# Second group's first expert values placed among the last steps of the first group's last tile, in other PSUM banks

## The chip, the cores and the metric

The kernel runs on one core of one Trainium2 chip. The time is device microseconds of one execution. Before the change three runs took 868.99 us in the median (867.04 to 873.53).

The engines are named as in the profile: PE is TensorE (PEld its weight loads), ACT is ScalarE, DVE is VectorE, POOL is GpSimd, SP is the engine that issues the transfers. PSUM, where PE puts its results, has eight banks, called 0 to 7 here; a bank holds 128 rows of 512 float32 values.

## The reference, cut to what matters

Two blocks, each followed by a layer normalisation: a linear attention block over 4 x 1024 tokens of 128 features (`_L0_attn_ref`), and a mixture of 1024 reachable tiny experts (`_L0_ffn_ref`). The change lies in the second block. For each token, and each of 8 heads, it picks the 16 best experts by two key scores, weights the expert's first-layer value with a softmax of the scores, and sums the second-layer rows:

```python
wd = table_down[indices]
wu = table_up[indices]
h = jnp.einsum('bnd,bnhkd->bnhk', xn, wd)
h = jax.nn.gelu(h, approximate=False) * jax.nn.softmax(scores, axis=-1)
out = jnp.einsum('bnhk,bnhkd->bnd', h, wu)
```

The index of an expert is `ix * 32 + iy` with `ix`, `iy` below 32, so that only 1024 experts can be reached. The kernel therefore gathers nothing: it computes `gelu(xn . table_down)` for all 1024 experts and all tokens (the "hidden values"), builds a 1024-wide row of softmax weights for each token that is zero for the experts that were not picked, multiplies the two and multiplies with `table_up`.

## The kernel before, in words

The attention block and the preparation of the expert block take the first part of the program. Then the 4096 tokens are worked through in 32 tiles of 128 tokens, in two groups of 16 tiles (`GROUPS`, `TG`); the hidden values of only one group fit in on-chip memory, in `hidden`. So each group has two stages:

- The **hidden stage**: the group's 2048 tokens are 4 chunks of 512 (`CG` = 4), the 1024 experts are 8 blocks of 128 (`EB` = 8), so there are 32 blocks. PE computes a block with three matmuls of 512 columns (L692 to L694), because the float32 operands are split in two halves, into one of four banks named by `HB[grp]`. ACT applies Gelu to the bank and writes `hidden` (L968). PE waits before each block for the Gelu that last used its bank (`hid_done`), ACT waits for the third matmul (`hid_full`). POOL makes the split operands `xn_hi` and `xn_lo` of a chunk (L389, L391) in two buffers, so it waits until the chunk two before is done on PE.
- The **tile stage**: one pass per tile (`tile` on each engine). For 12 steps (6 heads, two halves of the experts) PE spreads the tile's scores over 512 experts into the bank ring 0, 1, 2 (`a_fill`, L717), ACT makes a penalty for those below the cut (`a_cut`, L985), PE adds it (`a_penalty`, L723), ACT takes the exponential (`a_weight`, L992), and PE transposes and sums the result into bank 5 (first half) or 6 (second half) (`a_turn`, L527). DVE and POOL do two further heads through bank 4 (`d_fill`, L524; `d_cut`, L1347; `products`, L458; `add_heads`, L467), and PE adds them to banks 5 and 6 (`d_turn`). Bank 3 serves the transposition of the scores (`turn_parts`, `parts_out`), bank 7 the new scores and the tile's output. DVE multiplies banks 5 and 6 with `hidden` (`times_hidden`, L1354), PE multiplies with `up` into bank 7 (`outputs`, L759: 16 matmuls in the trace, and one transposition that adds the residual), and the layer normalisation follows: DVE's `moments`, `variance`, `add_eps` (L1359, L1364, L1368), POOL's `rsqrt` (L472, L474), ACT's `normalise` (L1010), which reads bank 7 and raises `res_ok`; then SP stores the tile.

The tiles overlap: while tile t is at its 12 steps, tile t-1 is finished and tile t+1 is prepared. In each group the first two and the last two tiles are written out, the twelve between are a loop of two tiles with six passes.

Each engine carries out its own list in the order written; the engines wait for each other through named semaphores. There is no planner. Between the groups the lists stand as follows. PE ends tile 15 (the last of the first group) with the last `a_turn`, `d_turn(t, 1)` and `outputs`, then waits for `res_ok` of tile 15 (L812) and starts the second group's hidden stage, a loop of two passes with two chunks each (L685). ACT ends with the last `a_weight`, `normalise` of tiles 14 and 15, loads the function table for Gelu (L964) and enters its loop over the chunks (L965). POOL does `rsqrt` of tile 15 and then the splits of chunks 6 and 7 (those of chunks 4 and 5 stand inside tiles 14 and 15). After the hidden stage ACT loads the table for exponentials (L970), and tile 16 begins with `a_cut` and `a_penalty`; its first two `a_fill` stand already in tile 15 and hold banks 0 and 1 through the hidden stage.

Of the kernel before, what the change touches and what calls it, by code (L numbers as in the profile page):

```python
# [27 lines left out]
ACT = mybir.ActivationFunctionType  # L28
# [10 lines left out]
CH = 512  # L39
CHUNKS = T // CH  # L40
TILES = T // P
GROUPS = 2
TG = TILES // GROUPS
CG = CHUNKS // GROUPS
# [10 lines left out]
EB = NEXP // P  # L55
# [4 lines left out]
NA, ND = len(A_HEADS), len(D_HEADS)  # L60
# [4 lines left out]
BIG = 2.0 ** 60  # L65
LOOP_ALIGN = 40

HB = ((1, 2, 4, 5), (4, 5, 6, 7))
RING = 3
AHEAD = 3  # L70
LOWEST = -3.0e38
# [60 lines left out]
def program(nc, a, out):  # L132
    with ExitStack() as ctx:
        def sb(name, shape, dt=F32):
            return ctx.enter_context(nc.sbuf_tensor(name, shape, dt))

        def sem(name):
            return ctx.enter_context(nc.semaphore(name))

        ps = ctx.enter_context(nc.psum_tensor("ps", [P, 8, 512], F32))  # L140
# [26 lines left out]
        down_hi, down_lo = (sb(f"down_{k}", [P, EB, P], F32R) for k in ("hi", "lo"))  # L167
        taps_hi, taps_lo = (sb(f"taps_{k}", [P, TAPS, P], F32R) for k in ("hi", "lo"))
        w1_hi, w1_lo = (sb(f"w1_{k}", [P, MLPB, P], F32R) for k in ("hi", "lo"))
        xn_hi, xn_lo = ([sb(f"xn_{k}{p}", [P, CH], F32R) for p in range(2)] for k in ("hi", "lo"))  # L170
# [14 lines left out]
        hidden = arena[:, 0:EB * TG * P].rearrange("p (b t) -> p b t", b=EB)  # L185
# [37 lines left out]
        def wk(n):  # L223
# [35 lines left out]
        S = {n: sem(n) for n in (  # L259

            "w_in", "wq_in", "late_in", "x_in0", "x_in1", "x_in2", "x_in3", "ident_ok", "pool_const", "pool_step",
            "dve_step", "dve_setup", "setup_pe", "setup_act", "act_vec", "phi0_ok", "x_turned", "xT_done", "fence",
            "passed", "cand_ok",

            "y_full", "sq_done", "var_full", "var_ln", "rs_done", "norm_done", "vT_turned", "v_done",

            "phi_q_full", "phi_k_full", "phi_q_done", "phi_k_done", "qmat_ok", "s_full", "neg_ok", "alpha_ok",
# [24 lines left out]
        def fence(eng, n):  # L292

            eng.drain().then_inc(S["fence"], 1)
            eng.wait_ge(S["fence"], ENGINES * n)
# [224 lines left out]
        def _(pe):  # L520
            mm = nc.tensor.matmul
# [46 lines left out]
            with pe.Fori(0, B) as i:  # L568
                for n, (p, j) in enumerate(units):
                    c = i * 2 + p  # L570
# [16 lines left out]
            with pe.Fori(0, B // 2) as i:  # L587
# [24 lines left out]
                for p in range(2):  # L612
                    b = i * 2 + p
                    pe.wait_ge(S["pks_done"], b + 1)
                    for n in range(8):
                        ins = mm(ps[:, 4 * p + 2, 0:P], pks_tok[p][:, n, :], vrow[:, bass.ds((b * 8 + n) * E, E)],
                                 start=(n == 0), stop=(n == 7))
# [3 lines left out]
            for b in range(B):  # L621
                p = b % 2
# [12 lines left out]
            with pe.Fori(0, B // 2) as i:  # L635
                for k in range(5):
                    if k < 4:
                        pe.wait_ge(S["a_done"], i * 4 + k + 1)
                        pe.wait_ge(S["att_lo_ok"], i * 2 + k // 2 + 1)
                        for n in range(TAPS):  # L640
# [4 lines left out]
                                     stop=(n == TAPS - 1))  # L645
# [7 lines left out]
            with pe.Fori(0, B) as i:  # L653
                for p in range(2):
                    c = i * 2 + p
                    pe.wait_ge(S["a_lo_ok"], c + 1)
                    for m in range(MLPB):
# [5 lines left out]
                           stop=True).then_inc(S["m_full"], 1)  # L663
# [17 lines left out]
                    one(ps[:, 4 + k, :], ones_m[:, :], sq[k]).then_inc(S["len_full"], 1)  # L681
            fence(pe, STAGES)

            def hidden_values(grp, pairs):
                with pe.Fori(grp * CG // 2 + pairs[0], grp * CG // 2 + pairs[1]) as i:  # L685
                    for p in range(2):
                        c = i * 2 + p
                        pe.wait_ge(S["xn_lo_ok"], c + 1)
                        for n in range(EB):
                            pe.wait_ge(S["hid_done"], c * EB + n + 1)  # L690
                            bank = ps[:, HB[grp][n % len(HB[grp])], :]
                            mm(bank, down_hi[:, n, :], xn_hi[p][:, :], start=True, stop=False)  # L692
                            mm(bank, down_hi[:, n, :], xn_lo[p][:, :], start=False, stop=False)  # L693
                            mm(bank, down_lo[:, n, :], xn_hi[p][:, :], start=False, stop=True).then_inc(S["hid_full"], 1)  # L694


            def scores(t, q, half):
# [49 lines left out]
            def d_turn(t, hf):  # L747
                pe.wait_ge(S["d_sum"], 2 * t + hf + 1)
                sum_up(wgt[hf * ND], hf, False, True).then_inc(S["d_turned"], 1)

            def outputs(t, q, part, scored):

                n4 = EB // 4
                if part == 0:
                    pe.wait_ge(S["ct_used"], 2 * t + 2)
                    pe.wait_ge(S["sim_evac"], scored)
                    need(pe, S["res_ok"], t)
                for n in range(n4 * part, n4 * part + n4):
                    mm(ps[:, 7, 0:P], ztT[q][:, n, :], up[:, n, :], start=(n == 0), stop=False, skip_group_check=True)  # L759
                if part == 3:  # L760
                    pe.wait_ge(S[f"x2_in{q}"], 8 * (t - q) + 16)
                    turn(ps[:, 7, 0:P], x2_tile[q], ident[:, :], start=False, stop=True).then_inc(S["out_mm"], 1)
# [32 lines left out]
            for grp in range(GROUPS):  # L795
                t0 = grp * TG
                if not grp:
                    for half in range(2):
                        scores(0, 0, half)
                    pe.wait_ge(S["sim_evac"], 1)  # L800
                    for half in range(2):
                        scores(1, 1, half)
                    hidden_values(0, (0, 1))
                    pe.wait_ge(S["split_ok"], 1)
                    turn_parts(0, 0)
                    hidden_values(0, (1, CG // 2))
                    pe.wait_ge(S["sp_evac"], 1)
                    turn_parts(0, 1)
                else:
                    pe.wait_ge(S["d_cut"], 2 * ND * t0)  # L810
                    pe.wait_ge(S["ct_used"], 2 * t0)
                    pe.wait_ge(S["res_ok"], t0)  # L812
                    hidden_values(grp, (0, CG // 2))
                pe.wait_ge(S["hid_done"], len(HB[0]) + (grp + 1) * CG * EB)
                if not grp:
                    for n in range(2):
                        a_fill(0, 0, n)
                tile(t0, 0, True)
                tile(t0 + 1, 1, False)
                with pe.Fori(t0 // 2 + 1, (t0 + TG) // 2 - 1) as i:  # L820
                    for p in range(2):
                        tile(i * 2 + p, p, False)
                for p in range(2):
                    tile(t0 + TG - 2 + p, p, False)
                t = t0 + TG - 1
                a_turn(t, 1, 2 * NA - 1)
                d_turn(t, 1)
                for part in range(4):
                    outputs(t, 1, part, min(t + 3, TILES))


        @block.scalar
        def _(act):
            f = nc.scalar.activation
# [5 lines left out]
            for name, credit in (("var_ln", 2), ("v_done", 2), ("phi_q_done", 2),  # L840
                                 ("m_done", MLPB), ("u_done", 2), ("hid_done", len(HB[0]))):
                act.sem_inc(S[name], credit)
# [27 lines left out]
            with act.Fori(0, B) as i:  # L870
# [11 lines left out]
                for p in range(2):  # L882
                    c = i * 2 + p
# [25 lines left out]
            for b in range(B):  # L909
                p = b % 2  # L910
# [21 lines left out]
            with act.Fori(0, B) as i:  # L932
                for p in range(2):
                    c = i * 2 + p
# [27 lines left out]

            def hidden_values(grp):
                act.preload_act_table_set("gelu_and_others")  # L964
                with act.Fori(grp * CG, (grp + 1) * CG) as c:  # L965
                    for n in range(EB):
                        act.wait_ge(S["hid_full"], c * EB + n + 1)
                        f(hidden[:, n, bass.ds((c - grp * CG) * CH, CH)],  # L968
                          ps[:, HB[grp][n % len(HB[grp])], :], ACT.Gelu).then_inc(S["hid_done"], 1)
                act.preload_act_table_set("natural_log_exp_and_others")  # L970
# [36 lines left out]
            def normalise(t, q):  # L1007
                act.wait_ge(S["rstd_ok"], t + 1)
                need(act, S[f"stored{q}"], 8 * (t - q))
                f(res[q], ps[:, 7, 0:P], ACT.Identity, bias=shift_out[q], scale=rstd[q]).then_inc(S["res_ok"], 1)  # L1010
# [22 lines left out]
            for grp in range(GROUPS):  # L1033
                t0 = grp * TG
                if not grp:
                    scores_out(0, 0)
                    scores_out(1, 1)
                else:
                    act.wait_ge(S["ct_used"], 2 * t0)
                hidden_values(grp)  # L1040
                if not grp:
                    gap_exp(0)
                    log_sum(0)
                    factors(0)
                tile(t0, 0, True)
                tile(t0 + 1, 1, False, True)
                with act.Fori(t0 // 2 + 1, (t0 + TG) // 2 - 1) as i:
                    for p in range(2):
                        tile(i * 2 + p, p, False)
                for p in range(2):  # L1050
                    tile(t0 + TG - 2 + p, p, False)
                a_weight(t0 + TG - 1, 1, 2 * NA - 1)
                normalise(t0 + TG - 2, 0)
                normalise(t0 + TG - 1, 1)


        @block.vector
        def _(dve):
# [311 lines left out]
            def tile(t, q, first, t0):  # L1370
# [35 lines left out]
                if first:  # L1406
                    dve.wait_ge(S["hid_done"], len(HB[0]) + (t0 // TG + 1) * CG * EB)
                times_hidden(t, q, 0, t0)
# [75 lines left out]
```

## Time and profile before

| what | value |
|---|---|
| three runs, median (lowest to highest) | 868.99 us (867.04 to 873.53) |
| the profiled execution, its own time | 867.64 us |
| its span, first to last instruction | 865.9 us |
| busy: PE, ACT, DVE, POOL (share of the span) | 92%, 81%, 74%, 43% |
| hidden stage of the first group, in the 40 slices | slices 13 and 14 (about 271 to 295 us) |
| hidden stage of the second group | slices 27 and 28 (about 570 to 595 us) |
| mean granted TensorE clock | 0.982 of full speed |

The profiled execution takes 1.74 us more than its span; what lies around the span is the start and the end of the program. The page splits the span in 40 slices of 21.6 us; around 570 us the row of DVE falls from 9 to 1 and 3 and that of ACT to 5. A granted clock of 1.00 is TensorE's full 2.4 GHz, 0.50 is 1.2 GHz.

### The profile page before, as it was taken

The page shows a single profiled execution, that of the slowest core. Times are in us where ns is not written, and L with a number is a line of the kernel's source. Part 1 is how long each engine was busy: PE and PEld are TensorE (multiplying, and loading weights), DVE is VectorE, ACT ScalarE, POOL GpSimd, SP SyncE. Part 2 cuts the span into 40 slices and gives each one's busy share as a digit, 9 for nine tenths or more (in the row PEclk, how much of TensorE's full clock was granted, in tenths as well). Part 3 has the DMA queues.
Part 4 walks back from the last instruction along what each step waited for, and adds up shares of the span by engine and source line. Part 5 has one row for each costly group of instructions (what it writes and reads, how often), then busy time and mean ns, then how long its engine had stood idle before and what let it go on. Part 6 is the DMA issues. An engine that isn't in the chain of part 4 may idle for free.

```text
span 865.9 us, 19041 instructions
## 1 busy us (share of the span) xinstructions
PE 795.6 (92%) x4467; PEld 612.2 (71%) x4531; DVE 638.3 (74%) x3425; ACT 703.3 (81%) x1239; POOL 371.3 (43%) x441
## 2 busy tenths in 40 slices
PE   5896899989856899999999999988999999999997
PEld 5332555756425678888888888866788888888885
DVE  3466566872066299999999999913999999999982
ACT  3885463454596899999999999959999999999995
POOL 0100005413121365565665656613556566565552
PEclk9998999999998999999999999989999999999999
DMA  8000000000000000000000000000000000000000
GB/s 217 1 0 0 0 1 0 0 1 0 0 0 16 1 7 11 14 15 9 9 18 9 9 18 10 11 13 6 2 15 16 9 9 18 9 9 18 6 7 14
DMA packets 23192, 11.43 MB, mean 13 GB/s; under 512 B 2396, under 2 KB 23024, under 8 KB 23152
## 3 DMA queue, kind: packets, MB, share of 16 engines
q1 hardware_dynamic: 23152, 10.98, 4.6%
q8 instruction: 15, 0.25, 0.1%
q14 instruction: 25, 0.20, 0.1%
HBM read 4.68 MB, written 2.10 MB: 8 GB/s over the span
## 4 chain that ended last, share of the span: by engine, by line
PE 81%; ACT 8%; DVE 5%; issue 3%; DMA 1%; SPq 1%; POOL 0%; DVEq 0%; ACTq 0%; POOLq 0%
PE ps L527 25%; PE ps L524 15%; PE ps L717 11%; PE ps L723 8%; PE ps L759 6%; PE ps L668 3%; PE ps L692 2%; PE ps L693 2%; PE ps L694 2%; ACT arena L877 1%; ACT arena L881 1%; PE ps L642 1%; PE ps L644 1%; PE ps L643 1%; DVE arena L1125 1%
## 5 line engine op out<-in xcount | busy, mean ns | idle before, releaser
L527 PE MATMUL ps<-ident,arena 128*128 128x128 f32 x1933 | 294.7, 275 | 8.7 <-DMA arena<-in_x 8.4
L527 PEld LDWEIGHTS ps<-ident,arena 128*128 128x128 f32 x1933 | 243.0, 142 | 50.5 <-issue 7.8
L992 ACT ACTIVATE arena<-ps,arena 128x512 f32<-128x512 f32 x384 | 277.3, 722 | 0.9 <-PE ps L723 0.8
L985 ACT ACTIVATE arena<-ps,arena 128x512 bf16<-128x512 f32 x384 | 274.9, 716 | 1.6 <-PE ps L717 0.9
L717 PE MATMUL ps<-sel,att_lo 128*128 128x512 f32 x384 | 190.7, 497 | 1.6 <-ACT arena L992 1.2
L458 POOL TENSOR_TENSOR arena<-arena 128x512 f32<-128x512 f32 x128 | 131.8, 1052 | 104.8 <-DVE arena L1279 100.2
L1347 DVE SCALAR_TENSOR_TENSOR arena<-ps,arena 128x512 f32<-128x512 f32 x128 | 95.7, 748 | 48.8 <-PE ps L524 48.3
L467 POOL TENSOR_TENSOR arena<-arena 128x512 f32<-128x512 f32 x64 | 81.9, 1280 | 102.1 <-DVE arena L1347 102.1
L723 PE MATMUL ps<-arena,neg_ident 128*128 128x512 bf16 x320 | 122.0, 381 | 1.6 <-ACT arena L985 1.6
L717 PEld LDWEIGHTS ps<-sel,att_lo 128*128 128x128 f32 x384 | 72.9, 190 | 18.6 <-ACT arena L992 13.3
L759 PEld LDWEIGHTS ps<-up,arena 128*128 128x128 f32 x512 | 76.1, 191 | 8.3 <-DVE arena L1354 2.0
L759 PE MATMUL ps<-up,arena 128*128 128x128 f32 x512 | 76.9, 275 | 1.6 <-DVE arena L1354 1.6
L524 PE MATMUL ps<-sel,att_lo 128*128 128x512 f32 x128 | 72.0, 563 | 6.3 <-ACT arena L985 6.3
L1258 DVE MAX8 arena<-arena 128x8 f32<-128x32 f32 x512 | 62.9, 177 | 5.3 <-ACT arena L978 5.0
L1354 DVE TENSOR_TENSOR arena<-ps,arena 128x512 f32<-128x512 f32 x64 | 43.7, 683 | 14.7 <-PE ps L527 14.4
L404 POOL CAST att_hi<-arena 128x1028 fp32r<-128x1028 f32 x4 | 4.2, 1048 | 114.4 <-DVE arena L1186 102.5
L1292 DVE MATCH_REPLACE8 arena<-arena 128x66 f32<-128x66 f32 x256 | 50.7, 212 | 0.0
L524 PE MATMUL ps<-keymat,arena 128*128 128x256 f32 x128 | 41.4, 410 | 9.2 <-DMA arena<-xnT 6.1
L723 PEld LDWEIGHTS ps<-arena,neg_ident 128*128 128x128 bf16 x384 | 37.5, 98 | 14.3 <-ACT arena L985 7.5
L1340 DVE CAST att_lo<-ps 128x512 fp32r<-128x512 f32 x64 | 43.9, 685 | 4.9 <-PE ps L527 1.8
L524 PE MATMUL ps<-arena,mean_m 128*128 128x512 f32 x80 | 40.2, 629 | 6.5 <-ACT arena L947 6.5
L968 ACT ACTIVATE arena<-ps 128x512 f32 x64 | 38.0, 600 | 8.3 <-PE ps L694 3.9
(185 smaller groups left out, 1395.5 us busy)
## 6 DMA issues: line engine op xcount, KB each, us to landing
arena<-in_x SPq DMA_DIRECT2D x4, 512.0 KB, 6.3
arena<-xnT SPq DMA_DIRECT2D x32, 64.0 KB, 1.9
arena<-x2T SPq DMA_DIRECT2D x32, 64.0 KB, 1.8
out<-arena SPq DMA_DIRECT2D x32, 64.0 KB, 1.6
arena<-in_table_down SPq DMA_DIRECT2D x1, 512.0 KB
arena<-in_ffn_wq SPq DMA_DIRECT2D x1, 512.0 KB, 7.2
w<-in_W SPq DMA_DIRECT2D x2, 256.0 KB, 5.5
up<-in_table_up SPq DMA_DIRECT2D x1, 512.0 KB, 6.1
```

Source lines behind the costliest of these rows:

```text
L458: g.tensor_tensor(wgt[k].rearrange("p (i j) -> p i j", j=KEYS), euv[:, d, 0, hf * HI:(hf + 1) * HI].unsqueeze(2).broadcast_to([P, HI, KEYS ...
L467: g.tensor_tensor(wgt[hf * ND], wgt[hf * ND], wgt[hf * ND + 1], ALU.add).then_inc(S["d_sum"], 1)
L524: return mm(dst, lhsT, rhs, start=True, stop=True)
L527: return mm(dst, src, idn, is_transpose=True, start=start, stop=stop, skip_group_check=True)
L717: mm(ps[:, n % RING, :], splitT[q][:, h, :], sel[:, hf * HALF:(hf + 1) * HALF], start=True, stop=False, skip_group_check=True).then_inc(S[ ...
L723: mm(ps[:, n % RING, :], neg_ident[:, :], pen[n % 2], start=False, stop=True, skip_group_check=True).then_inc(S["a_acc"], 1)
L759: mm(ps[:, 7, 0:P], ztT[q][:, n, :], up[:, n, :], start=(n == 0), stop=False, skip_group_check=True)
L985: f(pen[n % 2], ps[:, n % RING, :], ACT.Relu, bias=cutb[q][:, h:h + 1], scale=-BIG).then_inc(S["a_pen"], 1)
L992: f(mexp[n % 2], ps[:, n % RING, :], ACT.Exp, bias=nbias[q][:, h:h + 1]).then_inc(S["a_exp"], 1)
L1258: ins = v.max(top[q][:, h, s, 0:8], sim[q][:, h, s, :])
L1292: heads(lambda h: v.match_replace(out=cand2[:, h, :], in_to_replace=best[:, h, 0:8], in_values=cand[:, h, :], imm_value=LOWEST))
L1347: v.scalar_tensor_tensor(out=wgt[k], in0=ps[:, 4, :], scalar=tau[q][:, h:h + 1], in1=wgt[k], op0=ALU.is_ge, op1=ALU.mult).then_inc(S["d_cu ...
```

## The change

The first chunk of the second group's hidden values (8 blocks, chunk 4), and after it the other chunks, are placed among the last steps of tile 15. To this end the second group's banks are 2, 3, 4 and 5 (before: 4, 5, 6, 7): bank 2 is free after the last `a_weight` of tile 15, bank 3 after the last `parts_out` of tile 16, bank 4 after the last `d_cut` of tile 15, bank 5 after its first `times_hidden`. Banks 6 and 7 stay with tile 15's end. DVE, POOL and SP keep their lists.

```diff
-HB = ((1, 2, 4, 5), (4, 5, 6, 7))
+HB = ((1, 2, 4, 5), (2, 3, 4, 5))
...
+            def next_hidden(grp, t):
+
+                c = grp * CG
+                pe.wait_ge(S["xn_lo_ok"], c + 1)
+                pe.wait_ge(S["sp_evac"], 2 * t + 4)
+                pe.wait_ge(S["d_cut"], 2 * ND * (t + 1))
+                for n in range(3):
+                    hidden_block(grp, c, 0, n)
+                d_turn(t, 1)
+                pe.wait_ge(S["ct_used"], 2 * t + 1)
+                for n in range(3, EB):
+                    hidden_block(grp, c, 0, n)
+                for part in range(4):
+                    outputs(t, 1, part, min(t + 3, TILES))
+                pe.wait_ge(S["xn_lo_ok"], c + 2)
+                for n in range(EB):
+                    hidden_block(grp, c + 1, 1, n)
+                hidden_values(grp, (1, CG // 2))
...
                 else:
-                    pe.wait_ge(S["d_cut"], 2 * ND * t0)
-                    pe.wait_ge(S["ct_used"], 2 * t0)
                     pe.wait_ge(S["res_ok"], t0)
-                    hidden_values(grp, (0, CG // 2))
...
                 a_turn(t, 1, 2 * NA - 1)
-                d_turn(t, 1)
-                for part in range(4):
-                    outputs(t, 1, part, min(t + 3, TILES))
+                if grp + 1 < GROUPS:
+                    next_hidden(grp + 1, t)
+                else:
+                    d_turn(t, 1)
+                    for part in range(4):
+                        outputs(t, 1, part, TILES)
...
                 act.preload_act_table_set("gelu_and_others")
-                with act.Fori(grp * CG, (grp + 1) * CG) as c:
+                first = grp * CG
+                if grp:
+                    for n in range(EB):
+                        act.wait_ge(S["hid_full"], first * EB + n + 1)
+                        f(hidden[:, n, 0:CH], ps[:, HB[grp][n % len(HB[grp])], :], ACT.Gelu).then_inc(S["hid_done"], 1)
+                    normalise(grp * TG - 1, 1)
+                    act.wait_ge(S["ct_used"], 2 * grp * TG)
+                    first += 1
+                with act.Fori(first, (grp + 1) * CG) as c:
...
-                else:
-                    act.wait_ge(S["ct_used"], 2 * t0)
                 hidden_values(grp)
...
                 normalise(t0 + TG - 2, 0)
-                normalise(t0 + TG - 1, 1)
+                if grp + 1 == GROUPS:
+                    normalise(t0 + TG - 1, 1)
```

`hidden_block` is the body of the old inner loop (one wait for `hid_done`, three matmuls), now a function of its own.

PE's list at the end of tile 15, before. L527 with `a_exp` is the last `a_turn`, L527 with `d_sum` is `d_turn`, L759 is `outputs`, L692 to L694 a block of hidden values.

```order
L527 MATMUL ps<-ident,arena 128x128 [waits a_exp]
L527 MATMUL ps<-ident,arena 128x128 x3
L527 MATMUL ps<-ident,arena 128x128 [waits d_sum]
L527 MATMUL ps<-ident,arena 128x128 x3
L759 MATMUL ps<-up,arena 128x128 [waits res_ok,sim_evac,ct_used]
L759 MATMUL ps<-up,arena 128x128 x7
L527 MATMUL ps<-ident,arena 128x128 [waits x2_in1]
L685 UNCONDITIONAL_BRANCH [waits res_ok,ct_used,d_cut]
L685 ISA
L690 ISA [waits xn_lo_ok]
L692 MATMUL ps<-xn_hi0,down_hi 128x512 [waits hid_done]
```

The same place in the changed list, where L687 to L689 are the three matmuls of a block and L781 is `outputs`; five blocks stand between `d_turn` and `outputs`, of which the first is shown.

```order
L527 MATMUL ps<-ident,arena 128x128 [waits a_exp]
L527 MATMUL ps<-ident,arena 128x128 x3
L687 MATMUL ps<-xn_hi0,down_hi 128x512 [waits d_cut,hid_done,sp_evac,xn_lo_ok]
...
L527 MATMUL ps<-ident,arena 128x128 [waits d_sum]
L527 MATMUL ps<-ident,arena 128x128 x3
L687 MATMUL ps<-xn_hi0,down_hi 128x512 [waits hid_done,ct_used]
...
L781 MATMUL ps<-up,arena 128x128 [waits res_ok,sim_evac,ct_used]
L781 MATMUL ps<-up,arena 128x128 x7
L527 MATMUL ps<-ident,arena 128x128 [waits x2_in1]
L687 MATMUL ps<-xn_hi1,down_hi 128x512 [waits hid_done,xn_lo_ok]
```

The eight blocks of chunk 4 moved ahead of `outputs`, three of them ahead of `d_turn`, and the wait for `res_ok` no longer stands between `outputs` and chunk 5.

ACT's list at the same place, before (L1010 is `normalise`):

```order
L992 ACTIVATE arena<-ps,arena 128x512 [waits a_turned,a_acc]
L1010 ACTIVATE arena<-ps,arena 128x128 [waits stored0,rstd_ok]
L1010 ACTIVATE arena<-ps,arena 128x128 [waits stored1,rstd_ok]
L964 ACT_TABLE_LOAD [waits ct_used]
L965 UNCONDITIONAL_BRANCH
```

And in the changed list, where L1040 is `normalise` and L991 the Gelu of chunk 4:

```order
L1022 ACTIVATE arena<-ps,arena 128x512 [waits a_turned,a_acc]
L1040 ACTIVATE arena<-ps,arena 128x128 [waits stored0,rstd_ok]
L986 ACT_TABLE_LOAD
L991 ACTIVATE arena<-ps 128x512 [waits hid_full] x8
L1040 ACTIVATE arena<-ps,arena 128x128 [waits stored1,rstd_ok]
L995 UNCONDITIONAL_BRANCH [waits ct_used]
```

The table load and eight Gelus moved ahead of tile 15's `normalise`; the other 24 Gelus stand behind it.

## Rows read from the trace of the kernel before

**Rows 1.** The page: the span, and the group of the Gelus (busy, mean ns).
```profile
span 865.9 us, 19041 instructions
L968 ACT ACTIVATE arena<-ps 128x512 f32 x64 | 38.0, 600 | 8.3 <-PE ps L694 3.9
```

**Rows 2.** PE's waits from 560 to 600 us: engine, line, waited for, us, times, longest.
```profile
PE ps L524 <- ACT arena L985: 3.0, 1, 3.0
PE ps L692 <- ACT arena L1010: 2.9, 1, 2.9
PE ps L759 <- DVE arena L1354: 0.8, 1, 0.8
```

**Rows 3.** The chain of waits in order of time: start us, us, what.
```profile
562.33 1.45 PE ps L527 x12
563.80 0.70 DVE arena L1354
564.55 2.05 PE ps L759 x16
566.75 0.31 DVE arena L1359
...
568.69 0.47 ACT arena L1010
569.15 0.43 issue
```

**Rows 4.** Stretches: us, PE busy (count), PEld, DVE, ACT, POOL, granted clock, DMA.
```profile
569.59:575.60 6.01, 6.01 (x14) 4.75 (x15) 0.00 (x0) 3.06 (x5) 0.00 (x0) 0.50 0.05 14
575.60:594.47 18.87, 18.87 (x83) 15.23 (x82) 0.00 (x0) 16.35 (x28) 5.83 (x6) 1.00 0.00 0
594.47:597.46 2.99, 0.00 (x0) 0.13 (x2) 0.00 (x0) 2.88 (x5) 0.00 (x0) 1.00 0.00 0
```

**Rows 5.** Timeline, ACT at the change of group: start us, us, engine, line, tile.
```profile
562.52 0.45 ACT L1010 ACTIVATE arena<-ps,arena 128x128 f32<-128x128 f32 x1
...
569.16 1.28 ACT L964 ACT_TABLE_LOAD   x1
```

**Rows 6.** Timeline, POOL's split of chunk 6, in brackets its wait before.
```profile
578.29 0.61 POOL L389 CAST xn_hi<-xnT 128x512 fp32r<-128x512 f32 x1 [9.63 <-PE ps L694]
...
578.99 1.29 POOL L391 TENSOR_TENSOR xn_lo<-xnT,xn_hi 128x512 fp32r<-128x512 f32 x1
```

**Rows 7.** Timeline, first and last of five ACT instructions back to back in tile 16.
```profile
598.34 0.68 ACT L985 ACTIVATE arena<-ps,arena 128x512 bf16<-128x512 f32 x1
...
600.62 0.71 ACT L985 ACTIVATE arena<-ps,arena 128x512 bf16<-128x512 f32 x1
```

**Rows 8.** Start of tile 0: PE's first matmul after its wait, and two stretches as in rows 4.
```profile
298.50 0.58 PE L524 MATMUL ps<-sel,att_lo 128*128 128x512 f32 x1 [3.30 <-ACT arena L985]
299.00:300.00 1.00, 1.00 (x4) 0.49 (x3) 0.88 (x4) 1.00 (x2) 0.96 (x1) 0.58 0.00 0
300.00:302.00 2.00, 2.00 (x9) 1.58 (x8) 1.82 (x15) 1.57 (x4) 0.07 (x1) 0.50 0.00 0
```

**Rows 9.** Timeline, the first `a_cut` of tiles 0, 1, 2, 14, 16, 17, 18 and 30.
```profile
297.73 0.67 ACT L985 ACTIVATE arena<-ps,arena 128x512 bf16<-128x512 f32 x1
314.41 0.70 ACT L985 ACTIVATE arena<-ps,arena 128x512 bf16<-128x512 f32 x1
330.55 0.70 ACT L985 ACTIVATE arena<-ps,arena 128x512 bf16<-128x512 f32 x1
527.91 0.70 ACT L985 ACTIVATE arena<-ps,arena 128x512 bf16<-128x512 f32 x1
596.50 0.69 ACT L985 ACTIVATE arena<-ps,arena 128x512 bf16<-128x512 f32 x1
612.19 0.70 ACT L985 ACTIVATE arena<-ps,arena 128x512 bf16<-128x512 f32 x1
628.25 0.70 ACT L985 ACTIVATE arena<-ps,arena 128x512 bf16<-128x512 f32 x1
825.25 0.70 ACT L985 ACTIVATE arena<-ps,arena 128x512 bf16<-128x512 f32 x1
```

**Rows 10.** DMA queues: the only one with packets from 360 to 530 us; instruction packets, 530 to 600 us.
```profile
q1 hardware_dynamic: 4320, 1.97, 4.0%
...
q8 instruction: 3, 0.05, 0.3%
```

More of the change, by code:

```diff
@@ L682, in _, with hidden_block @@
             fence(pe, STAGES)
+            def hidden_block(grp, c, p, n):
+                pe.wait_ge(S["hid_done"], c * EB + n + 1)
+                bank = ps[:, HB[grp][n % len(HB[grp])], :]
+                mm(bank, down_hi[:, n, :], xn_hi[p][:, :], start=True, stop=False)
+                mm(bank, down_hi[:, n, :], xn_lo[p][:, :], start=False, stop=False)
+                mm(bank, down_lo[:, n, :], xn_hi[p][:, :], start=False, stop=True).then_inc(S["hid_full"], 1)
             def hidden_values(grp, pairs):
@@ L689, in hidden_values @@
                         for n in range(EB):
[L690 to L694, printed above, removed]
+                            hidden_block(grp, c, p, n)
+            def next_hidden(grp, t):
[15 more added lines that the diff above has]
+                hidden_values(grp, (1, CG // 2))
             def scores(t, q, half):
```

## The prediction

> **What bounds the kernel now.** I read the page first, then the chain of waits around the change of group, then the stretches with the granted clock, then the timelines of PE, ACT and POOL there, and last the tile times of both groups. The change touches one place, the passage from tile 15 to tile 16, some 35 us of a span of 865.9 us [rows 1].
>
> In that passage PE is the engine that sets the end, and its work comes with three idle stretches [rows 2]: 0.8 us for DVE's last product, 2.9 us for ACT's `normalise` of tile 15, and 3.0 us after the hidden values. The chain shows the first two in order [rows 3]: the twelve transpositions end at 563.8, DVE's product takes until 564.55, `outputs` until 566.7, then DVE, POOL and ACT normalise tile 15, one after the other, until 569.15, and 0.43 us later PE starts the hidden values at 569.59. From 563.80 to there are 5.79 us, of which PE works 2.2.
>
> The idle stretch has a second price. In the first 6.01 us of the hidden values the granted clock is 0.50, that is 1.2 GHz, and the 14 matmuls there take 0.43 us each; in the 18.87 us after that it is 1.00, 2.4 GHz, and 83 matmuls take 0.227 each [rows 4]. A block of three is 0.682 us at full clock, 32 blocks 21.83; they took 24.88 (569.59 to 594.47). So the low clock cost 3.05 us. The engine had been idle 2.9 us before.
>
> At full clock ACT is not the limit: one Gelu takes 0.60 us [rows 1], and five ACT instructions of the same size, 0.68 to 0.71 us long, start 0.57 apart (598.34 to 600.62 in four steps) [rows 7]. After the last block, ACT's last Gelu, its table load and the first `a_cut` leave PE idle for 2.99 us [rows 4].
>
> **The change, part by part.** *PE work moved.* No matmul is added or removed. From the end of the last `a_turn` on PE has, in both kernels, four transpositions (a third of 1.45 us: 0.48), 17 instructions of `outputs` (564.55 to 566.75: 2.2), and 32 blocks. In the new order, at full clock, that is 0.48 + 2.2 + 21.83 = 24.5 us from 563.80 - 0.48 = 563.32, so to 587.8, if nothing stalls. Before, it ended at 594.47.
>
> *Does something stall the first eight blocks?* The new waits ahead of block 0 are for work that is over: the split of chunk 5, the later one, was made in tile 15 ahead of `add_heads`, and `d_cut` and `parts_out` of that tile are DVE work ahead of the product that released `outputs` before. I cost them at nothing; the cover is some microseconds of slack. ACT is the nearer one. Its `normalise` of tile 14 ends at 562.97, then come 1.28 us of table load [rows 5], so the first Gelu can start at 564.25 and end at 564.85. PE needs that bank again for block 4, after three blocks, `d_turn` and one more block: 563.32 + 4 x 0.68 + 0.48 = 566.5. So the table load is hidden. `d_turn` lands three blocks later (2.05 us), DVE's product then ends about 566.6 instead of 564.5, and `outputs` asks for it only after block 7, at 563.32 + 8 x 0.682 + 0.48 = 569.26. Hidden, with 2.6 us to spare.
>
> *The new wait.* ACT now holds `normalise` of tile 15 between the Gelus of chunks 4 and 5, so the Gelus queue behind DVE and POOL. `outputs` runs 569.26 to 571.4; from the start of `outputs` to the start of `normalise` the chain took 4.14 us (564.55 to 568.69) [rows 3], so it starts at 573.4 and, with 0.47, ends at 573.9. Meanwhile PE fills its four banks: 571.4 + 4 x 0.682 = 574.2. Block 12 needs the first Gelu of chunk 5, done at 573.9 + 0.6 = 574.5. PE stalls 0.3 us. Bounds: 0, and 1.3 if the chain takes 1 us more than it did. I take 0.3.
>
> *ACT behind PE.* ACT leaves that point four banks behind. With a pitch of 0.57 (two of the same kind, back to back) its 24th Gelu starts at 573.9 + 23 x 0.57 = 587.0, before PE's last block is done at 588.1: caught up, nothing lost. With 0.68, the pitch it has when it follows PE, it starts at 589.5, and 1.3 us are lost. I take the first, since rows 7 show ACT with its input waiting; the range keeps 1.3.
>
> *POOL, SP.* POOL's split of chunk 6 takes 2 us (0.61 and 1.29) [rows 6] and stands behind `rsqrt`, so it ends about 575.6; PE wants chunk 6 after four more blocks, at 577.2. That of chunk 7 follows block 15 by 2 us and is wanted eight blocks later. The store of tile 15 goes 4.7 us later, and two loads queue behind it on SP, for tiles 17 and later, wanted a whole tile afterwards. Nothing on the path.
>
> *Sum.* PE ends the hidden values at 587.8 + 0.3 = 588.1 instead of 594.47: 6.3 us earlier (2.9 + 0.8 idle and 3.05 low clock go, 0.3 comes, the rest is rounding). Tile 16 then starts with the same 3 us of ACT work ahead.
>
> *The clock after that wait.* Three PE idle stretches of about 3 us stand around the two hidden stages. After 2.9 us [rows 2] and after 3.30 us at the start of tile 0 [rows 8] the clock went to 0.50; after 2.99 us at the start of tile 16 it stayed 1.00 [rows 4]. The last one remains in the new kernel, at another moment. Two of three: I take a fall as the likelier. Its price: tile 0 with the low clock took 314.41 - 297.73 = 16.68 us, tile 16 without 15.69 [rows 9], so 1.0 us. Bounds: 0 and, for a stretch twice as long, 2.0.
>
> The profiled execution took 867.64 us. 867.64 - 6.3 + 1.0 = **862.3**. The three runs have a median 1.35 us above it and reach from 0.6 below to 5.9 above, so I move the forecast up a little within that: 862.6, 0.7% below the median.
>
> **Rivals.**
> - *No fall at tile 16* (one of three stretches shows it): 861.3. Chance 0.25.
> - *ACT stays behind* with a pitch near 0.68: PE's banks empty late, tile 16 starts 1.3 us later, 863.6 with the fall. For it: the Gelus in the loop wait on a register value. Against: rows 7. Chance 0.15.
> - *The low clock comes anyway* somewhere in the new passage, between the blocks and `outputs` or after the stall: 3.05 us are not saved, 865.4. Against: the low stretch of before followed 2.9 us without one matmul, and here the longest gap is a tenth of that. Chance 0.08.
> - *The second group's tile loop gets slower*, which ends on the other side. PE's program has 30 rows more ahead of that loop, so the loop lies elsewhere in instruction memory. If each of its six passes then had to wait for its instructions: the three larger instruction packets from 530 to 600 us took 0.3% of 16 engines for 70 us [rows 10], about 1.1 us each; one such wait a pass is 6.7 us, 862.3 + 6.7 = 869.0, slower than the profiled run. It decides from 0.9 us a pass. Against it: twelve tiles took 197.36 us in the first group's loop (330.55 to 527.91) and 197.00 in the second's (628.25 to 825.25) [rows 9], two copies at different places, and in the first no instruction packet moved [rows 10]. Chance 0.04. The Trainium skill, "Runtime: NRT & Kernel Launch", section "Instruction fetch mechanics", has the rule that speaks for it: a taken branch whose target lies outside the part of the program then held on chip waits for a fetch. By that rule a loop that no longer fits would pay in every pass; the trace shows a loop that pays in none.
> - *Nothing is gained*, because the new waits hold PE as long as the old: about 868. Chance 0.03.
>
> The forecast itself has 0.45.
>
> **Numbers.** 862.6 us; the range 860.2 to 867.0 takes in 861.3 less 0.6 of run scatter and a little for a smaller stall, the backlog, the low clock in the hidden stage, and the median's 1.35 on top; it leaves out the loop and the lost change, and the far ends of the scatter. One per cent, 8.7 us, is about what a measurement of this kernel can tell from no change. A gain beyond it needs no fall at tile 16, no stall, and a before at its median: 0.12. Slower by over 1% needs more than two instruction waits a pass: 0.03. Within: 0.85.
>
> **What would show it.** In the changed profile: no idle stretch over 1 us on PE between 562 and 588, clock 1.00 there, chunk 4's table load beside PE's first blocks, a single wait of PE of some 0.3 us for the first Gelu of chunk 5, the hidden values over 6 us earlier, ACT's last Gelu within 0.8 us of PE's last block, tile 16 at 15.7 or 16.7 us. A wait of PE for ACT growing through chunks 5 to 7 would mean the backlog; a clock of 0.50 between 565 and 588 would take half the gain; loop tiles of the second group off 16.4 us would mean the program's place matters.

## The result and the profile after

The changed kernel takes 863.76 us in the median of 17 runs (861.76 to 868.62); the kernel before, in 17 runs of the same series, 871.6 us (867.04 to 874.49). The ratio is 0.9928, with a 95% interval of 0.9907 to 0.9949: 4 to 8 us less, clear of no change, and under 1%. The forecast was 862.6 us. The medians lie 7.8 us apart, more than the 6.3 us that the profiles show below at the change of group; the interval takes in both, and no profile shows where the rest comes from.

The page of the changed kernel (span; busy us, share and instructions of PE; the granted clock in 40 slices):

```profile
span 865.4 us, 19054 instructions
PE 801.6 (93%) x4531; PEld 611.7 (71%) x4531; DVE 638.8 (74%) x3425; ACT 703.0 (81%) x1239; POOL 371.3 (43%) x441
PEclk9999999999977999999999999999999999999999
```

The span is only 0.5 us shorter than that of before [rows 1], although the medians lie 7.8 us apart. So the first question to such a pair of profiles is where the rest went. The first `a_cut` of tiles 0, 1, 15, 16, 17, 18 and 30 in the changed kernel (L1015 there), and that of tile 15 before:

```profile
303.56 0.67 ACT L1015 ACTIVATE arena<-ps,arena 128x512 bf16<-128x512 f32 x1
320.36 0.70 ACT L1015 ACTIVATE arena<-ps,arena 128x512 bf16<-128x512 f32 x1
551.06 0.70 ACT L1015 ACTIVATE arena<-ps,arena 128x512 bf16<-128x512 f32 x1
596.15 0.69 ACT L1015 ACTIVATE arena<-ps,arena 128x512 bf16<-128x512 f32 x1
611.83 0.70 ACT L1015 ACTIVATE arena<-ps,arena 128x512 bf16<-128x512 f32 x1
627.88 0.70 ACT L1015 ACTIVATE arena<-ps,arena 128x512 bf16<-128x512 f32 x1
824.74 0.70 ACT L1015 ACTIVATE arena<-ps,arena 128x512 bf16<-128x512 f32 x1
```
```profile
545.07 0.70 ACT L985 ACTIVATE arena<-ps,arena 128x512 bf16<-128x512 f32 x1
```

Tile 0 starts at 303.56 instead of 297.73 [rows 9]: this execution lost 5.83 us before the change's code is reached. From tile 15 to tile 16 it takes 45.09 us instead of 51.43: 6.34 us gained. From tile 18 to tile 30 the two take nearly the same (627.88 to 824.74 is 196.86 us, before 197.00). Without the early loss the profiled time of 867.14 us would be 861.3.

The early loss is low clock. Two stretches up to tile 0 of the execution before, then of that after (columns as in rows 4, the granted clock third from the end):

```profile
0.00:100.00 100.00, 76.98 (x244) 38.25 (x245) 51.75 (x95) 64.42 (x108) 6.12 (x17) 0.97 0.18 47
230.00:297.73 67.73, 46.14 (x152) 29.16 (x150) 31.17 (x136) 52.29 (x89) 12.96 (x14) 0.92 0.02 5
```
```profile
0.00:100.00 100.00, 77.33 (x238) 37.55 (x239) 49.59 (x90) 62.08 (x105) 6.11 (x17) 0.95 0.18 47
230.00:303.56 73.56, 53.23 (x158) 31.99 (x156) 31.37 (x136) 53.83 (x91) 12.94 (x14) 0.86 0.02 5
```

The kernels do not differ there. In the ten profiles of this study tile 0 starts anywhere between 297.20 and 303.56 us, and the start follows the granted clock: its mean up to tile 0 is 0.97 in the four profiles that get there before 299 us, 0.95 in the three around 301 and 0.94 in the three after 303. From there to tile 15 all take 247.3 to 247.5 us (245.9 where tile 0 was kept busy, the last experiment), and from tile 17 to the end of the span 253.3 to 253.7. So spans and single times say little here; I compare the **passage**, from the first `a_cut` of tile 15 to that of tile 17: 612.19 - 545.07 = 67.12 us before, 611.83 - 551.06 = 60.77 after.

Inside the passage, stretches of the changed kernel: eight blocks, `d_turn` and `outputs` up to about 577, the other 24 blocks, and the wait ahead of tile 16.

```profile
569.07:577.00 7.93, 7.93 (x49) 6.84 (x47) 0.69 (x1) 5.87 (x9) 0.00 (x0) 1.00 0.09 27
577.00:594.11 17.11, 16.90 (x74) 13.29 (x72) 1.98 (x19) 13.55 (x24) 6.58 (x8) 1.00 0.01 4
594.11:596.98 2.87, 0.00 (x1) 0.03 (x1) 0.00 (x0) 2.76 (x5) 0.00 (x0) 1.00 0.00 0
```

Against rows 4 the stretch at 0.50 is gone. PE's waits from 565 to 600 us, against the three of rows 2:

```profile
PE ps L745 <- ACT arena L1015: 2.9, 1, 2.9
PE ps L687 <- ACT arena L998: 0.2, 1, 0.2
```

The waits for DVE's product (0.8) and for `normalise` (2.9) are gone; 0.2 us for a Gelu came; the one ahead of tile 16 is as before.

ACT in the changed kernel (L1040 is `normalise`, of tile 14 and then of tile 15; L986 the table load; L991 the first Gelus of chunk 4; L998 the Gelus of chunk 5):

```profile
568.50 0.45 ACT L1040 ACTIVATE arena<-ps,arena 128x128 f32<-128x128 f32 x1
568.97 1.28 ACT L986 ACT_TABLE_LOAD   x1
570.26 1.79 ACT L991 ACTIVATE arena<-ps 128x512 f32<-128x512 f32 x3
...
579.17 0.46 ACT L1040 ACTIVATE arena<-ps,arena 128x128 f32<-128x128 f32 x1 [3.24 <-POOL arena L474]
579.53 3.73 ACT L998 ACTIVATE arena<-ps 128x512 f32 x7
```

The table load lies beside PE's first blocks. The 3.24 us are what ACT now waits for DVE and POOL; PE fills its four banks meanwhile. Then Gelus of 0.60 us follow each other: the first five, whose banks were full, start 0.48 us apart, and from the sixth on ACT follows PE again, 0.68 apart.

### The profile page after: what moved, and what is told of

Its sections match the earlier page's. It is cut to its first block, busy times and chain, and to the rows that moved or that the text cites. A ratio compares the mean times of both kernels' runs of the same rounds, so it can differ in the third digit from the quotient of the medians.

```text
span 865.4 us, 19054 instructions
## 1 busy us (share of the span) xinstructions
PE 801.6 (93%) x4531; PEld 611.7 (71%) x4531; DVE 638.8 (74%) x3425; ACT 703.0 (81%) x1239; POOL 371.3 (43%) x441
## 4 chain that ended last, share of the span: by engine, by line
PE 81%; ACT 7%; DVE 5%; issue 3%; DMA 1%; SPq 1%; DVEq 0%; POOL 0%; ACTq 0%; POOLq 0%
PE ps L527 25%; PE ps L524 15%; PE ps L739 11%; PE ps L745 9%; PE ps L781 6%; PE ps L668 3%; PE ps L687 2%; PE ps L689 2%; PE ps L688 2%; ACT arena L899 1%; ACT arena L903 1%; PE ps L642 1%; PE ps L644 1%; PE ps L643 1%; DVE arena L1154 1%
## 5 line engine op out<-in xcount | busy, mean ns | idle before, releaser
L527 PE MATMUL ps<-ident,arena 128*128 128x128 f32 x1933 | 294.3, 275 | 9.9 <-DMA arena<-in_x 9.6
L527 PEld LDWEIGHTS ps<-ident,arena 128*128 128x128 f32 x1933 | 242.5, 142 | 52.0 <-issue 8.1
L1015 ACT ACTIVATE arena<-ps,arena 128x512 bf16<-128x512 f32 x384 | 274.8, 716 | 1.7 <-PE ps L739 1.0
L745 PE MATMUL ps<-arena,neg_ident 128*128 128x512 bf16 x384 | 146.1, 380 | 7.7 <-ACT arena L1015 7.7
L781 PEld LDWEIGHTS ps<-up,arena 128*128 128x128 f32 x512 | 76.2, 191 | 7.4 <-DVE arena L1383 1.0
L781 PE MATMUL ps<-up,arena 128*128 128x128 f32 x512 | 76.8, 274 | 0.8 <-DVE arena L1383 0.8
L524 PE MATMUL ps<-arena,mean_m 128*128 128x512 f32 x80 | 43.0, 667 | 6.5 <-ACT arena L969 6.5
L524 PE MATMUL ps<-arena,wsq 128*128 x80 | 39.8, 632 | 5.6 <-DVE arena L1159 3.6
```

Source lines behind the costliest of these rows:

```text
L524: return mm(dst, lhsT, rhs, start=True, stop=True)
L527: return mm(dst, src, idn, is_transpose=True, start=start, stop=stop, skip_group_check=True)
L745: mm(ps[:, n % RING, :], neg_ident[:, :], pen[n % 2], start=False, stop=True, skip_group_check=True).then_inc(S["a_acc"], 1)
L1015: f(pen[n % 2], ps[:, n % RING, :], ACT.Relu, bias=cutb[q][:, h:h + 1], scale=-BIG).then_inc(S["a_pen"], 1)
```

## The experiments

The theory: the gain is idle time of PE (the waits for DVE's product and for `normalise`) and the low clock that followed it; what is left is ACT's 3 us ahead of tile 16. "The clock falls at tile 16" below means a granted clock of 0.50 right behind that wait. The passages of all ten profiles, with the start of the first `a_cut` of tiles 15 and 17 (us); where the first `a_cut` of tile 16 stands elsewhere in the program, tile 16 has no length:

| kernel | tile 15 | tile 17 | passage, us | tile 16, us | clock falls at tile 16 |
|---|---|---|---|---|---|
| before | 545.07 | 612.19 | 67.12 | 15.69 | no |
| the change | 551.06 | 611.83 | 60.77 | 15.68 | no |
| banks alone | 550.47 | 617.39 | 66.92 | 16.99 | yes |
| PE kept busy | 545.22 | 611.15 | 65.93 | 17.34 | yes |
| outputs first | 550.78 | 614.94 | 64.16 | 16.76 | yes |
| change, early cuts | 548.29 | 607.76 | 59.47 | | no |
| change, later normalise | 544.54 | 604.77 | 60.23 | 15.68 | no |
| change, both | 548.97 | 607.90 | 58.93 | | no |
| the change again | 547.64 | 608.38 | 60.74 | 15.68 | no |
| both, tile 0 kept busy | 544.43 | 605.04 | 60.61 | | yes |

### The banks alone

```diff
-HB = ((1, 2, 4, 5), (4, 5, 6, 7))
+HB = ((1, 2, 4, 5), (2, 3, 4, 5))
...
                     pe.wait_ge(S["d_cut"], 2 * ND * t0)
+                    pe.wait_ge(S["sp_evac"], 2 * t0 + 2)
```

> The kernel before with the second group's banks 2, 3, 4, 5 alone, the order of the work unchanged (and one wait more for bank 3). Measure: from the first a_cut of tile 15 to the first a_cut of tile 17, 67.12 us before, 60.77 after. My theory, that the order makes the gain: no change, 67.1 with the low clock at the start of the hidden stage as before (64.1 should the low clock not come in this execution). Rival, that the banks themselves cost time (PE and ACT in neighbouring banks): a block's pace or ACT's Gelu of 0.60 us moves.

One run, 872.8 us beside a median of 872.14 for the kernel before. The passage is 66.92 us. Its stretches: the first blocks, the rest of the hidden values, and the start of tile 16.

```profile
575.00:578.00 3.00, 3.00 (x7) 2.39 (x8) 0.00 (x0) 1.42 (x2) 0.00 (x0) 0.53 0.07 22
578.00:598.37 20.37, 20.37 (x90) 16.52 (x88) 0.00 (x0) 17.94 (x30) 5.82 (x6) 1.00 0.00 1
601.40:604.00 2.60, 2.60 (x9) 1.78 (x10) 2.06 (x12) 2.60 (x5) 0.00 (x0) 0.56 0.00 0
```

The low clock came for about half as long as before (3 us instead of 6), which gave 1.5 us back, and then it came at tile 16 as well, which took 16.99 us instead of 15.69. That the passage is so near the expected 67.1 is luck, as the two nearly offset each other. 90 matmuls at full clock take 0.226 us each, and a Gelu 0.60, as before: the banks themselves cost and give nothing.

### PE kept busy in the wait

```diff
+                    pe.wait_ge(S["xn_lo_ok"], CG + 1)
+                    for _ in range(10):
+                        one(ps[:, 2, :], down_hi[:, 0, :], xn_hi[0][:, :])
                     pe.wait_ge(S["d_cut"], 2 * ND * t0)
```

> The kernel before with ten extra matmuls of 512 columns (2.3 us, their result is not used) in PE's wait for normalise of tile 15. My theory, that the low clock of 1.2 GHz follows from PE standing idle there and costs 3.05 us: granted clock 1.00 through the hidden stage, its 32 blocks in 21.8 us instead of 24.9, first a_cut of tile 15 to that of tile 17 in 64.1 us instead of 67.12, the other 3.3 us of the gain not there. Rival, that the low clock belongs to the entry into the hidden stage (new weights for every matmul, the loop) and not to the wait: clock 0.50 again, 67.1.

867.31 us in the median of 10 runs, ratio 0.9957 (0.9937 to 0.9978). PE's timeline, with the ten extra matmuls first, and then the stretches of the hidden values and of the start of tile 16:

```profile
566.61 2.56 PE L524 MATMUL ps<-xn_hi,down_hi 128*128 128x512 f32 x10
569.74 0.49 PE L692 MATMUL ps<-xn_hi,down_hi 128*128 128x512 f32 x1 [0.57 <-ACT arena L1013]
```
```profile
569.74:591.77 22.03, 22.03 (x96) 17.93 (x96) 0.00 (x0) 19.39 (x32) 5.82 (x6) 1.00 0.01 4
594.76:596.30 1.54, 1.46 (x6) 0.82 (x7) 1.01 (x5) 1.54 (x4) 0.00 (x0) 1.00 0.00 0
596.30:599.70 3.40, 3.40 (x14) 2.81 (x12) 1.69 (x14) 2.55 (x5) 1.59 (x2) 0.50 0.00 0
```

The hidden values run at 1.00 throughout, in 22.03 us instead of 24.88: 2.85 us, with every wait for `normalise` still in place. The rival, that the low clock belongs to the entry into that stage, is out. That the low clock merely failed to come in this one execution is less likely: it came in both profiles that have this wait unfilled (before, and the banks alone), and the whole kernel was faster over 10 runs. At tile 16 the clock fell this time, and that tile took 1.65 us longer (17.34 against 15.69); without it the passage would be 64.3, where 64.1 was expected.

### outputs first

```diff
-HB = ((1, 2, 4, 5), (4, 5, 6, 7))
+HB = ((1, 2, 4, 5), (2, 3, 4, 5))
...
+                    pe.wait_ge(S["sp_evac"], 2 * t0 + 2)
                     pe.wait_ge(S["ct_used"], 2 * t0)
-                    pe.wait_ge(S["res_ok"], t0)
                     hidden_values(grp, (0, CG // 2))
+                    pe.wait_ge(S["res_ok"], t0)
```

> A smaller change: banks 2, 3, 4, 5 and PE no longer waits for normalise of tile 15 before the hidden stage, but outputs stays ahead of the blocks and ACT keeps its order (both normalise, table load, Gelus). My theory: PE starts the blocks at once after outputs, fills four banks, and then waits 1.6 us for the first Gelu, which stands behind normalise and the table load; 28 blocks after that: 4.3 us less than before, 62.8 from the first a_cut of tile 15 to that of tile 17, if the clock stays at 1.00; about 65 if it falls in that wait. Rival, that only the wait for normalise counted and the blocks ahead of outputs buy nothing: 60.8 as in the change.

One run, 870.32 us beside a median of 872.14 for the kernel before. PE's waits up to the end of the hidden values, and two stretches: from `outputs` to the end of the hidden values, and the start of tile 16.

```profile
PE ps L692 <- ACT arena L969: 1.6, 1, 1.6
PE ps L759 <- DVE arena L1355: 0.8, 1, 0.8
```
```profile
569.50:596.10 26.60, 24.21 (x113) 19.77 (x113) 2.67 (x20) 19.69 (x33) 6.63 (x8) 1.00 0.04 10
599.13:602.00 2.87, 2.87 (x9) 2.05 (x10) 1.91 (x11) 2.51 (x5) 0.00 (x0) 0.50 0.00 0
```

The wait of 1.6 us for the first Gelu (L969) is there as expected, and the clock stayed at 1.00 through it. The passage is 64.16 us, with a fall at tile 16 that cost 1.07 (16.76 against 15.69): 63.1 without, where 62.8 was expected and 60.8 by the rival. So of the change's 6.35 us about 4.0 come from starting the hidden values without `res_ok`, 2.85 of them the clock; the other 2.3 come from putting blocks ahead of `d_turn` and `outputs`, which hides the wait for DVE's product (0.8) and that for the first Gelu (1.6).

### Early cuts

```diff
+                    t = grp * TG
+                    act.wait_ge(S["tau_ok"], t + 1)
+                    act.wait_ge(S["bias_ok"], t + 1)
+                    for n in range(2):
+                        a_cut(t, 0, n)
                     normalise(grp * TG - 1, 1)
...
-                    a_cut(t, q, n)
+                    if n >= cut:
+                        a_cut(t, q, n)
...
-                tile(t0, 0, True)
+                tile(t0, 0, True, cut=2 if grp else 0)
```

> The change, and besides the first two a_cut of tile 16 on ACT are moved from behind the hidden stage into ACT's 3.2 us of waiting for tile 15's normalise. My theory: ACT has room there, so two cuts of 0.57 us leave the path behind the last Gelu and PE's third idle stretch shrinks from 3 us to about 1: first a_cut of tile 15 to that of tile 17 in 59.5 us instead of 60.77. Rival, that tile 16 is bound by DVE, not by ACT's start: 60.7.

860.9 us in the median of 5 runs, ratio 0.9897 (0.9862 to 0.9932); the passage is 59.47 us, 1.3 less than the change's. ACT's timeline (L1020 the two cuts, L1045 `normalise` of tile 15, L1005 the table load, L1027 the first `a_weight` of tile 16):

```profile
573.07 1.26 ACT L1020 ACTIVATE arena<-ps,arena 128x512 bf16<-128x512 f32 x2
576.40 0.46 ACT L1045 ACTIVATE arena<-ps,arena 128x128 f32<-128x128 f32 x1 [2.08 <-POOL arena L474]
...
592.04 1.28 ACT L1005 ACT_TABLE_LOAD   x1
593.34 0.69 ACT L1027 ACTIVATE arena<-ps,arena 128x512 f32<-128x512 f32 x1
```

The cuts take 1.2 of the 3.2 us of waiting, and the table load is followed at once by the first exponential. PE's wait ahead of tile 16 falls from 2.9 us to two, of 0.95 and 0.88. Tile 16's start was bound by ACT, not by DVE.

### A later normalise

```diff
-                    normalise(grp * TG - 1, 1)
-                    act.wait_ge(S["ct_used"], 2 * grp * TG)
                     first += 1
+                    for n in range(EB):
+                        if n == 3:
+                            normalise(grp * TG - 1, 1)
+                        act.wait_ge(S["hid_full"], first * EB + n + 1)
+                        f(hidden[:, n, CH:2 * CH], ps[:, HB[grp][n % len(HB[grp])], :], ACT.Gelu).then_inc(S["hid_done"], 1)
+                    act.wait_ge(S["ct_used"], 2 * grp * TG)
+                    first += 1
```

> The change, with tile 15's normalise on ACT moved behind the first three Gelus of chunk 5, so that no Gelu waits for DVE and POOL. My theory: the only thing that the held normalise costs is PE's wait of 0.4 us for the first Gelu of chunk 5; that goes, ACT's Gelus follow PE one by one, first a_cut of tile 15 to that of tile 17 in 60.4 us instead of 60.76 (1.0 to 1.7 more should the clock fall at tile 16). Rival, that normalise delays more than it shows, through POOL's splits behind rsqrt: 59.5 or less.

One run, 860.07 us beside a median of 870.85 for the kernel before; the passage is 60.23 us, 0.54 less than the change's, where 0.4 was expected. PE's waits from 558 to 595 us have one row left:

```profile
PE ps L745 <- ACT arena L1020: 2.9, 1, 2.9
```

So the held `normalise` cost about half a microsecond, through PE's wait for the first Gelu of chunk 5, and nothing through POOL.

### Both, and the change again

> Both together: the first two a_cut of tile 16 ahead of chunk 5's Gelus and normalise of tile 15 behind three of them. My theory: the two gains add up, since one lies at chunk 5 and the other behind the last Gelu: first a_cut of tile 15 to that of tile 17 in 59.1 us (59.47 with the cuts alone, 60.76 in the change); the median some 2 us under the change's. Rival, that the cuts now fill ACT where Gelus want to run, since the wait that they used is gone: 59.5 or more.

> The change itself once more, to compare it on the same chip with the version that has both edits, and for a second profile: a passage of 60.8 us from the first a_cut of tile 15 to that of tile 17 if the clock stays at 1.00 at tile 16, 1.0 to 1.7 us more if it falls there, as it did in three of the five profiles so far that have PE idle for 3 us ahead of tile 16; the blocks at full clock in either case. Rival, that the full clock in the new passage was luck of one execution: hidden blocks at 0.43 us a matmul.

With both edits the passage is 58.93 us, with the change alone 60.74, as in its first profile. The two gains add up (1.3 and 0.5), and the full clock in the new passage was no luck of one execution. The medians do not tell the two apart, where some 2 us were expected: 863.67 us in 6 runs (858.85 to 864.55; ratio 0.9909, 0.9875 to 0.9943) and 863.67 us in 7 runs (862.02 to 866.6; ratio 0.9926, 0.99 to 0.9953). A difference of 1.8 us is lost in the 6 us by which the part before tile 0 varies. By the passage this version is faster than the change; by the median that is not shown.

### Tile 0 kept busy

```diff
                     for n in range(2):
                         a_fill(0, 0, n)
+                    for _ in range(10):
+                        one(ps[:, 6, :], down_hi[:, 0, :], xn_hi[0][:, :])
                 tile(t0, 0, True)
```

This stands on top of the version with both edits.

> The version with both edits, and ten extra matmuls of 512 columns (2.3 us, their result is not used) in PE's 3.3 us of waiting ahead of tile 0, in the first group, where the clock fell in every profile so far. My theory, that an idle PE is what the low clock follows: no 0.50 at tile 0, the first a_cut of tile 0 to that of tile 1 in 15.7 us, as tile 16 has it at full clock, instead of 16.7 to 16.8; the passage from tile 15 to 17 stays at 58.9. Rival, that tile 0 is slower than tile 16 for another reason (its first run through the code, DVE later): 16.7 at a clock of 1.00.

860.2 us in the median of 6 runs, ratio 0.9901 (0.9868 to 0.9934). Stretches: tile 0, from its first `a_cut` to that of tile 1, and the start of tile 16.

```profile
298.57:313.85 15.28, 13.71 (x82) 10.51 (x84) 14.16 (x92) 14.47 (x29) 9.01 (x10) 1.00 0.03 9
589.69:593.50 3.81, 3.81 (x15) 3.12 (x15) 1.40 (x11) 3.05 (x5) 2.05 (x2) 0.56 0.02 4
```

Tile 0 took 15.28 us at 1.00, where the version with both edits took 16.78 (301.49 to 318.27) and the kernel before 16.68 [rows 9] with the low clock; 15.7 was expected. The rival is out: the low clock came at tile 0 in all nine profiles without the extra matmuls, and tile 0 is no slower than tile 16 at full clock. At tile 16, however, the clock fell behind two short waits, and the passage came out at 60.61 instead of 58.9. PE's two idle stretches ahead of tile 16, in brackets behind the first matmul after each, first with the early cuts alone, where the clock stayed at 1.00, then here:

```profile
592.25 0.49 PE L524 MATMUL ps<-sel,att_lo 128*128 128x512 f32 x1 [0.95 <-issue]
594.08 0.50 PE L739 MATMUL ps<-sel,att_lo 128*128 128x512 f32 x1 [0.88 <-ACT arena L1027]
```
```profile
587.86 0.49 PE L524 MATMUL ps<-sel,att_lo 128*128 128x512 f32 x1 [0.95 <-issue]
589.69 0.50 PE L739 MATMUL ps<-sel,att_lo 128*128 128x512 f32 x1 [0.88 <-ACT arena L1034]
```

The lengths are the same. So shorter waits don't keep the clock up every time, and the gain of the early cuts (1.3 us) is lost when it falls (60.61 is 1.68 more than 58.93).

## Why the prediction was right, and where it missed

**PE's work, and the waits that go** held. From tile 15's first cut PE ends the hidden values after 594.47 - 545.07 = 49.40 us before and 594.11 - 551.06 = 43.05 after: 6.35 us earlier, where 6.3 stood. Its parts are shown apart by two runs: 2.85 us of clock (3.05 in the prediction) and the rest idle time.

**What was costed at nothing** cost nothing. The table load ran beside PE's first blocks, no wait for the four new semaphores appears on PE, POOL's split of chunk 6 was made in time, and the later store held nobody.

**The new wait** was sized about right: 0.3 us; block 12 starts 0.60 us behind the matmul before it where 0.23 is the pace, and taking the held `normalise` away gave 0.54.

**ACT behind PE** was right in its sign and wrong in its size. I took 0.57 us a Gelu and let ACT catch up only at the end of 24. The Gelus ran 0.48 apart and had caught up after five; it made no difference, but 0.57 is from instructions of 0.7 us and a Gelu takes 0.6.

**The clock at tile 16** is the step that missed. I called a fall the likelier, at 1.0 us. In both profiles of the change it stayed at 1.00: the first rival came true, to which I had given 0.25. Over the seven profiles with PE idle for some 3 us there, it fell in three, and then cost 1.07, 1.30 and 1.65 us. So the chance was nearer half, and the price was too low: I took it from a slow tile 0 and a fast tile 16, and tile 0 at full clock turned out to take 15.28 us, so that the low clock costs tile 0 itself 16.78 - 15.28 = 1.50. Without the fall the sum is 861.3, and that is what the profiled execution of the change comes to once its 5.83 us of early loss are taken off (867.14 - 5.83).

**The run scatter** was taken from three runs and is wider: 17 runs of the kernel before have a median of 871.6, not 868.99. That forecast and result agree to 1.2 us in the median is partly luck: the fall that did not come (1 us too much, if the other runs are like the two profiled ones) and the early low clock (some 2 us too little) offset each other.

**The rivals.** The second group's loop keeps its pace (196.86 us for twelve tiles, 197.00 before), so its new place in the program costs nothing. The Trainium skill, "Runtime: NRT & Kernel Launch", section "Instruction fetch mechanics", has the rule that a taken branch to a part not held on chip waits for a fetch. The pace of the loop shows no such wait in either place. ACT did not stay behind. The low clock did not come between tile 15's first cut and the end of the hidden values in any of the six profiles with the new order. The new semaphores held nothing.

**What stays open**: what decides, from one execution to the next, whether the clock falls behind a wait of the same length. The runs show that the clock stayed up where the wait was filled with matmuls (the hidden values and tile 0, one profile each), that a wait of 3 us may or may not bring it down, and that the same holds of two waits of 0.95 and 0.88 us. The four falls at tile 16 were seen in five profiles taken on one chip, and there was none in three profiles taken on another; for the first pair, before and after, the chip is not on record. Three of the four are in kernels with the old order, the fourth has the new. So neither the chip nor the order of the work is excluded as a cause.

## What to carry to other kernels

Where the profile shows PE idle at a change of stage, price the granted clock of the stretch behind the wait as well as the wait: here 2.9 us of idle time were followed by a slow stretch that cost another 2.85, and ten throw-away matmuls alone gave those back. The way to fill such a wait was to ask which PSUM banks are already free and start the next stage in them; and once an engine is given a new wait, look what of the later work on that engine can run in it (two cuts, 1.3 us). If the run scatter is several times the effect, measure the changed passage between two marks in the profile rather than the whole.

## What the runs showed of the hardware

- The time lost to low clock ahead of tile 0 differed by up to 6 us between executions, though the code up to there is the same: tile 0 started between 297.20 us (mean granted clock 0.97) and 303.56 us (0.94).
- A granted clock of 0.50 at the start of tile 16 cost 1.07, 1.30 and 1.65 us, at tile 0 1.50; in the hidden stage, where PE alone sets the pace, 6 us of it cost 2.85.
- Gelus of 512 columns, 0.60 us long each, started 0.48 us apart when their inputs were waiting, and 0.68 apart when they followed PE. A table load took 1.28 us in every place; where the next instruction's input was ready, it started within 0.02 us of the load's end (568.97 + 1.28, next at 570.26).
